# Output-weight splits of a decoder layer: all four heads of a half in one slot

## The diff under test

In groups with both neighbours, the splits of half 0 were made two heads in slot 4 and two in slot 5, those of half 1 two in slot 6 and two in slot 7. Now all four of a half are made in slot 4 and in slot 6. ScalarE makes the high parts right behind the query's high part and ahead of the exponentials, where it made them at the end of the slot. GpSimd makes two low parts ahead of the mask of unit j-1 and two behind it. SyncE issues the four loads of half 1 together in slot 5. Half 0 of the first group (slot 5) and half 1 of the last (slot 6) had all four in one slot before and keep that slot.

```diff
 def out_splits(j, first, last):
-            return [(j // 2 - 2, 2 * (j % 2) + e) for e in range(2)] if j >= 4 else []
+            return [(j // 2 - 2, h) for h in range(GROUP)] if j in (4, 6) else []
 # sync
                 if j == 5:
-                    load_out(g, 1, (0, 1))
-                if j == 6:
-                    load_out(g, 1, (2, 3))
+                    load_out(g, 1, range(GROUP))
 # scalar, slot_of
                 if not (last and j == UNITS - 1):
                     query_high(g, j + 1)
+                for half, h in out_splits(j, first, last):
+                    out_high(g, half, h)
                 for k, odd, loads in contexts(g, j - 1, first, last):
                     quantise_context(k, odd)
...
                     value_high(g, j // GROUP)
-                for half, h in out_splits(j, first, last):
-                    out_high(g, half, h)
 # gpsimd, slot_of
+                splits = out_splits(j, first, last)
+                for half, h in splits[:2]:
+                    out_low(g, half, h)
                 if not first or j >= 1:
                     mask_probs(g, j - 1)
+                for half, h in splits[2:]:
+                    out_low(g, half, h)
                 if j % GROUP == 2 and not (last and j > GROUP):
                     key_low(g, j // GROUP + 1)
-                for half, h in out_splits(j, first, last):
-                    out_low(g, half, h)
```

## The computation

```python
q = (x @ wq.T)   # 32 heads of 128
k = (x @ wk.T)   # 8 heads
v = (x @ wv.T)   # 8 heads
s = einsum('bhgnd,bhmd->bhgnm', qg, k) * scale      # masked: j <= i and i - j < 128
p = softmax(s)
o = einsum('bhgnm,bhmd->bhgnd', p, v)
x = layernorm(x + o.reshape(...) @ wo.T)
# then x = layernorm(x + fake_quant(x) @ fake_quant(ctx)), and the feed-forward part
```

## Where the time went without the edit

| | |
|---|---|
| median of 3 runs | 1681.37 us (1678.73 to 1682.77) |
| the profiled execution | 1681.13 us, its span 1679.4 us |
| TensorE busy (matmul) | 1528.3 us, 91% of the span |
| VectorE busy | 956.9 us, 57% |
| ScalarE busy | 787.2 us, 47% |
| GpSimd busy | 874.4 us, 52% |
| mean granted TensorE clock | 0.953 |

### Profiler output for the unedited kernel

The page is one execution under the profiler, slowest core; times in us unless marked ns, Lnnn a source line. Parts: engine busy times, 40 slices in busy tenths (PEclk is TensorE's granted clock), DMA queues, the critical chain, the costliest instruction groups (busy, mean ns, idle before and its releaser), DMA issues. The chain is left out here.

```text
span 1679.4 us, 23481 instructions
## 1 busy us (share of the span) xinstructions
PE 1528.3 (91%) x7504; PEld 1243.2 (74%) x7521; DVE 956.9 (57%) x1498; ACT 787.2 (47%) x1601; POOL 874.4 (52%) x800
## 2 busy tenths in 40 slices
PE   3799999999997999999999999979887999999797
PEld 2588888888886788778887777867566888888543
DVE  6633333433355655556555655546855777777588
ACT  2322222222244444544454545542665666766564
POOL 5554444444555555555564656553547766667200
PEclk8799999999998999999999999989998999999899
DMA  4232332323326312121212121310203223333101
GB/s 150 76 113 111 114 112 100 112 112 117 133 82 213 98 64 87 62 87 62 87 62 94 59 91 62 114 38 1 89 1 100 89 99 112 112 112 105 58 38 64
DMA packets 61970, 150.98 MB, mean 90 GB/s; under 512 B 7392, under 2 KB 7776, under 8 KB 61920
## 3 DMA queue, kind: packets, MB, share of 16 engines
q1 hardware_dynamic: 61920, 150.37, 25.9%
HBM read 119.93 MB, written 30.41 MB: 90 GB/s over the span
## 5 line engine op out<-in xcount | busy, mean ns | idle before, releaser
L736 PE MATMUL ps<-xo_h,wb_h 128*128 128x512 f32 x672 | 268.7, 400 | 34.7 <-DVE xo_l L1811 32.1
L961 PE MATMUL ps<-xt_h,w_h 128*128 128x512 f32 x704 | 277.7, 394 | 14.0 <-ACT w_h L1323 14.0
L804 PE MATMUL ps<-wo_h,o_h 128*128 128x512 f32 x512 | 219.9, 430 | 66.8 <-POOL wo_l L1637 61.2
L962 PE MATMUL ps<-xt_l,w_h 128*128 128x512 f32 x704 | 276.5, 393 | 0.0
L737 PE MATMUL ps<-xo_l,wb_h 128*128 128x512 f32 x672 | 266.6, 397 | 0.0
L738 PE MATMUL ps<-xo_h,wb_l 128*128 128x512 f32 x672 | 266.5, 397 | 0.0
L1644 POOL TENSOR_TENSOR pm_l<-pt_l,upto 128x512 fp32r<-128x512 f32 x64 | 83.0, 1297 | 281.3 <-DVE pt_l L1898 281.3
L805 PE MATMUL ps<-wo_l,o_h 128*128 128x512 f32 x512 | 211.7, 413 | 0.0
L806 PE MATMUL ps<-wo_h,o_l 128*128 128x512 f32 x512 | 211.6, 413 | 0.0
L736 PEld LDWEIGHTS ps<-xo_h,wb_h 128*128 128x128 f32 x672 | 128.9, 192 | 69.1 <-POOL wb_l L1599 20.5
L1908 DVE TENSOR_TENSOR resid<-ps,resid 128x512 f32<-128x512 f32 x128 | 88.4, 691 | 158.0 <-PE ps L806 148.4
(11 more groups left out here) (166 smaller groups left out, 3316.9 us busy)
## 6 DMA issues: line engine op xcount, KB each, us to landing
raw<-w_att SPq DMA_DIRECT2D x47, 512.0 KB, 4.1
q_rows<-c SPq DMA_DIRECT2D x64, 256.0 KB, 2.0
q_raw<-q_rows SPq DMA_DIRECT2D x64, 256.0 KB, 2.6
wo_raw<-w_att SPq DMA_DIRECT2D x64, 256.0 KB, 4.2
w_raw<-w_gu SPq DMA_DIRECT2D x22, 512.0 KB, 4.6
resid<-w_gu SPq DMA_DIRECT2D x22, 512.0 KB, 4.4
d_raw<-w_down SPq DMA_DIRECT2D x22, 512.0 KB, 3.2
ctx_raw<-ctx_rows SPq DMA_DIRECT2D x16, 512.0 KB, 4.3
```

The source lines that it names most:

```text
L736: pe.matmul(prod_ps[i], wh, chunk(xo_h[i], c), start=(i in OPENS and c == 0), stop=False, skip_group_check=True)
L804: pe.matmul(into, oh, wo_h[half][:, h, :], start=(h == 0), stop=False)
L961: pe.matmul(dst, w, xt_h[:, c, rows], start=(c == 0), stop=False)
L962: last = pe.matmul(dst, w, xt_l[:, c, rows], start=False, stop=(c == DC - 1))
```

## Forecast, written ahead of the run

The prediction took TensorE to bound the kernel in the attention stage. From 1681.4 us it took off 64 us for waits and the slow clock and added 4 us for used-up slack: 1621 us, range 1612 to 1644.

## On the chip

The kernel now needs 3.7% less time.

| | before | after |
|---|---|---|
| median | 1680.26 us (1678.73 to 1682.77, 4 runs) | 1618.32 us (1616.08 to 1620.87, 4 runs) |
| profiled execution, span | 1679.4 us | 1614.4 us |
| TensorE busy (matmul) | 1528.3 us | 1501.5 us |
| GpSimd busy | 874.4 us | 879.5 us |
| mean granted TensorE clock | 0.953 | 0.973 |

The ratio is 0.963, 95% interval 0.9607 to 0.9653: the changed kernel is 62 us faster. 1621 us was forecast, with a range of 1612 to 1644.

A forecast was written before the change was run, and what follows sets the result against it.

The forecast's parts named there:

- TensorE bounds a slot, two slots of a group are too long: Attention stage: a slot without a wait takes 9.26 us, TensorE always busy; two per group take 13.51 and 14.11 us.
- Half 0 ready some 6 us early: With low parts moved a slot earlier, half 0 is ready at about 856.45, some 6 us before TensorE asks.
- The slow clock behind a wait is part of the price: In the two long slots the clock is 0.87 and 0.76; wait and slow clock together cost 9.1 us per group.
- The gross, 9.1 us a group, 64 us in all: Two long slots less two of 9.26 us give 9.1 us per group; over seven groups 64 us could go.
- The slack is used up now and then, 4 us: The mask, delayed by ScalarE's four early high parts, has 2.3 us slack; about 4 us off where that isn't enough.
- The way to the other side: ScalarE blocks the exponentials until slot 6's loads land; slots 4 and 6 lose 14 x 5 = 70 us; slower: 0.03.

## Looking back

### Why the prediction was right, and which of its terms was not

**The cause.** The time came from TensorE no longer waiting, twice a group, for the last low part of an output-weight half. There were 16 such waits, 66.5 us, and 2 are left, 11.8 us. This is shown, not only argued: when the changed kernel got back a wait of 2.8 us on average at the same 14 places, and nothing else, it took 1662.1 us, 44 of the 62 us lost again. And the waits need no particular one of the change's moves: splitting four heads in one slot at the old places within it took 1611.6 us, and leaving the splits in their four slots with the new order within each took 1597.6 us.

**TensorE bounds a slot, two slots of a group are too long.** Right. The prediction took them from windows of 13.51 and 14.11 us at clocks of 0.87 and 0.76, against 9.26 us. With one half made early alone the kernel took 1653.7 us, with the other alone 1641.1 us: 27 and 38 us gained, which add up to 65 us against 62 for both. One reading was short: the prediction put all the waits on low parts at 61.2 us, and with the one that the profile names "issue" they were 66.5 us.

**Half 0 ready some 6 us early.** Right: it is ready at 754.74 us, and TensorE starts on it at 760.09 us with no idle time, 5.35 us later.

**The slow clock behind a wait is part of the price.** Right: after a wait of 3.56 us eight matmuls started 0.43 us apart instead of 0.23, some 1.6 us. Of 65.0 us of span saved, 26.8 us are TensorE's busy time, for the same matmuls; 18.9 us of it is in the inner groups, where the granted clock went from 0.95 to 1.00, and 2.1 us is in the first stage, where nothing was changed.

**The gross, 9.1 us a group, 64 us in all.** Too small. It was measured against a clean slot of 9.26 us, but that slot held 58 matmuls and the two long ones 51 and 49, so without their waits they would have been shorter than 9.26 us. Where only the order within the slot was changed a group took 70.63 us, 8.83 us a slot. Against that the old group of 82.26 us held 11.6 us, and seven groups 81 us. The trace of the changed kernel has about the same: 54.7 us of waits and 26.8 us of busy time, less the 2.1 us of the first stage, are 79.4 us.

**The slack is used up now and then, 4 us.** This is the term that failed. The prediction said that two low parts fit into GpSimd's idle 3.93 us and that the mask has 2.3 us of room, and took off 4 us. The changed kernel has 16.0 us more of small waits than the kernel before, on the turned probabilities, the mask and the query, and it takes 20.7 us more than the one with the order alone. The largest part, 8.0 us where there were 1.6, stands at a place whose room the prediction did not look at. In slot 4 TensorE turns the values as soon as VectorE has made the low part of the turned probabilities, and in the kernel before that left 0.59 us of room (VectorE done at 850.36 + 0.68 = 851.04, TensorE at 851.63), not the mask's 2.3 us:

```profile
850.36 0.68 DVE L1898 TENSOR_TENSOR pt_l<-ps,pt_h 128x512 fp32r<-128x512 f32 x1
...
851.63 0.60 PE L794 MATMUL ps<-ident,v_raw 128*128 128x128 f32 x4
```

The chain is: ScalarE makes four high parts ahead of the exponentials, and in slot 6 first waits 1.60 us for loads; the exponentials, the turned probabilities and the mask are late by that; and GpSimd's work behind the mask makes the next query late. With two of the four high parts behind the exponentials the kernel took 1601.3 us, 17 us less. The term was 4 us and should have been some 21 us, the gross 64 us and should have been some 81. So both terms were too small by about 17 us, in opposite directions, and that the forecast of 1621 us met 1618.3 us is in part luck, because they cancelled.

**The way to the other side.** The mechanism named there, ScalarE standing before the exponentials until the loads of slot 6 land, does happen, at 1.60 + 0.18 us in the slot shown and not 5 us, and TensorE waits only 0.3 and 0.8 us in the slot behind it. The small waits of the inner groups left the granted clock at 1.00, but one wait for the mask in the first group was 3.19 us long, and the 4 us behind it ran at 0.60.

What stays open: the change shifted the time of loads too, and no run moved the loads alone. The kernel with two high parts in front has the same loads, and ScalarE waits 1.67 us for them in the same slot, so that wait by itself doesn't cost the 17 us; how much it adds to the four high parts is not shown, and neither is the part of the loads in the 3.6 us by which the order alone is faster still.

### What to carry to other kernels

When engines run slots in program order, list for each operand the moment it is made and the moment it is asked for; one that is made too late costs the waiting engine that gap every time, and the busy shares don't show it (GpSimd was 52% busy here). Moving it to in front of a wait of its own engine was enough here, two instructions at a time; gathering all four there delayed the softmax chain and gave 21 us less than the 83 us of the order alone. What a moved instruction delays has more than one reader, so look for the one with the least room (0.59 us here, not 2.3 us). Take the length of a clean slot from a whole period, or compare slots by their number of matmuls, and not from one slot.

### What the runs showed of the hardware

A wait of TensorE costs more than its length once the clock drops: 3.56 us of idle time brought 1.6 us of slow matmuls behind it, and the 39.7 us of waits put back brought 15.7 us of busy time. All 14 waits that the change removed, 3.56 to 5.28 us long, were followed by 4 us at a granted clock of 0.50 to 0.68. For shorter ones length alone didn't decide it: in the kernel with waits put back, six of 2.67 us, all in slot 6, and one of 2.52 us in slot 0 were followed by 4 us at 0.50 to 0.65, and five of 2.63 us, all in slot 0, by 4 us at 1.00. In the changed kernel waits of 0.3 to 0.8 us each left the clock of the inner groups at 1.00.
